# Layer norms moved behind their products, a folded key map, and a written-out tail order

### What does this kernel compute?

```python
def layernorm(x): return (x - mean(x)) / sqrt(var(x) + 1e-5)

x = x + attention16(layernorm(x), ctx, L0_xattn_*)        # 16 heads of 8, softmax, @ Wo + bo
h = layernorm(x)                                          # norm 1
logits = h @ L0_Wr                                        # top 2 of 8 experts
prob = trunc(onehot_weighted(softmax(top2(logits))))      # 0 unless a softmax weight is exactly 1
x = x + square(relu(h @ Ws1)) @ Ws2 + routed(h, prob)
q = layernorm(x) @ L1_Wq + L1_bq                          # norm 2
x = x + softmax(q @ (ctx @ L1_Wk + L1_bk).T) @ (ctx @ L1_Wv + L1_bv)
h = layernorm(x)                                          # norm 3
p = softmax(h @ L1_Ws + L1_bs).T                          # 8 experts choose 256 tokens each
vals, routes = top_k(p, 256)
y = (gelu(h[routes] @ W1 + b1) @ W2 + b2) * vals
x = x + scatter_add(routes, y)
```

### What was edited?

- Norms 1 to 3 are no longer applied to rows ahead of the transpose. PE transposes the residual rows themselves. The weights are centred on the chip by a product with `centre` (identity minus 1/128), which takes the mean out, and the row's scale is multiplied in behind the product: for the hidden part as its square on the output (`gain1`, the power -1 of the variance), for the scores in `scale1`, for the router in `scale2`.
- The query weights and the keys of the second attention are folded into one map per batch (`key_map`, `key_bias`), made once in phase 1. The product and ACT copy of the second queries are gone.
- The row sum of the second softmax comes from ACT's accumulate, in four instructions of one tile instead of one of four tiles; DVE's subtraction goes into ACT's bias.
- The normalised rows that are gathered later are written by POOL (`rows`) instead of DVE.
- Routers of batches 0 and 1 move one phase forward, phases 4 to 6 go away, and the tail order of every engine is written out.
- The filler products change: 10 to 4 ahead of an attention, 20 to 7 (and 4 more, earlier) around the indices, and the tail's counts of 76 behind phase 3 become 15.

The core of the diff, without the lists of buffers and semaphores, the plain moves of code into functions, and the orders of ACT, DVE and POOL, which follow PE's:

```diff
+            def weigh1(t, u, j0, j1):
+                act.wait_ge(sub1_done, u + 1)
+                for j in range(j0, j1):
+                    ins = nc.scalar.activation(p1[:, j], p1[:, j], ACT.Exp, bias=m1[:, t % 2, j:j + 1], scale=-1.0,
+                                               accum_out=den1[:, t % 2, j:j + 1])
+                ins.then_inc(exp1_done, 1)
...
+                    if b == 1 and s == 1:
+                        act.wait_ge(once_ps_done, 5)
+                        nc.scalar.copy(w_c[:], tail2_ps[:, 0:F0 + 2 * E])
+                        nc.scalar.copy(wq1_T[:], tail2_ps[:, P:2 * P]).then_inc(once_done, 1)
+                    if b == 1 and s == 4:
+                        act.wait_ge(once_ps_done, 6)
+                        nc.scalar.activation(key_map[:].rearrange("p b k -> p (b k)"), tail2_ps[:, 0:B * NK], ACT.Copy,
+                                             scale=-1.0).then_inc(once_done, 1)
+                    if b == 1 and s == 6:
+                        act.wait_ge(once_ps_done, 7)
+                        nc.scalar.activation(key_bias[:].rearrange("p b k -> p (b k)"), tail2_ps[:, 0:B * NK], ACT.Copy,
+                                             scale=-1.0).then_inc(once_done, 1)
...
             def transposes(n, b, ps, j0=0, j1=J):
-                src = xrow[:, b % 2, :, 0:D] if n == 3 else xn[:, n]
+                src = xn if n == 0 else res[:, b * J:(b + 1) * J, :]
                 for j in range(j0, j1):
                     ins = pe.transpose(ps[:, j * P:(j + 1) * P], src[:, j, :], ident)
...
                     pe.wait_ge(v8_done, b + 1)
                     if b >= 1:
-                        warm_prep(10)
+                        warm_prep(4)
                         pe.wait_ge(res2_done, b)
                         pe.wait_ge(top0_done, b)
...
+            def residual_T(n, t, u, ps, j0=0, j1=J):
+                pe.wait_ge((None, res1_done, res2_done, res3_done)[n], u + 1)
+                if n == 2 and t == 0:
+                    pe.wait_ge(once_done, 7)
+                elif n == 2 and t < B - 1:
+                    pe.wait_ge(sub2_done, t)
+                transposes(n, t, ps, j0, j1)
+            def hidden(u, j0, j1, ps):
+                cols = slice(j0 * P, j1 * P)
+                pe.wait_ge(xnT_done[1], u + 1)
+                pe.matmul(ps[1][0:F0, cols], w_c[:, 0:F0], xnT[:, 1, cols], start=True, stop=True).then_inc(hid_ps_done, 1)
...
+            def scores1(t, u, j0, j1, ps):
+                pe.wait_ge(xnT_done[2], u + 1)
+                for j in range(j0, j1):
+                    ins = pe.matmul(ps[:, j * NK:(j + 1) * NK], xnT[:, 2, j * P:(j + 1) * P], key_map[:, t, :], start=True, stop=True)
+                ins.then_inc(s1_ps_done, 1)
...
-                        if s == 8:
-                            if ph == B - 1:
-                                warm(10, 1)
-                            if t == B - 1:
-                                if j0 > 0:
-                                    pe.wait_ge(spread_done, 1)
-                                warm(14 if j0 == 0 else 3, 2 if j0 == 0 else 0)
-                            pe.wait_ge(xn_done[1], u + 1)
-                            transposes(1, t, ps[0], j0, j1)
-                        if s == 9:
-                            pe.wait_ge(xnT_done[1], u + 1)
...
+                    if b == 1 and s == 0:
+                        pe.wait_ge(once_done, 4)
+                        pe.wait_ge(centre_done, 1)
+                        pe.wait_ge(ld_ffn, 32)
+                        pe.wait_ge(ld_rt, 48)
+                        pe.matmul(tail2_ps[:, 0:F0], centre[:], w_s1[:], start=True, stop=True)
+                        for n in range(2):
+                            pe.matmul(tail2_ps[:, F0 + n * E:F0 + (n + 1) * E], centre[:], w_r[:, n, :], start=True, stop=True)
+                        pe.matmul(tail2_ps[:, P:2 * P], w_q[:, 1, :], centre[:], start=True, stop=True).then_inc(once_ps_done, 1)
+                    if b == 1 and s == 3:
+                        pe.wait_ge(once_done, 5)
+                        pe.matmul(tail2_ps[:, 0:B * NK], wq1_T[:], k1T[:].rearrange("p b k -> p (b k)"), start=True,
+                                  stop=True).then_inc(once_ps_done, 1)
+                    if b == 1 and s == 5:
+                        pe.wait_ge(once_done, 6)
+                        pe.matmul(tail2_ps[:, 0:B * NK], bq_rows[:], k1T[:].rearrange("p b k -> p (b k)"), start=True,
+                                  stop=True).then_inc(once_ps_done, 1)
+                    if t >= 0 and s == 5:
+                        if ph == B - 1:
+                            warm(4, 1)
+                        project(t, 0, J, tail1_ps)
+                    if t >= 0 and s == 6:
+                        residual_T(1, t, t, tail1_ps[0])
+                    if t >= 0 and s == 7:
+                        hidden(t, 0, J, tail1_ps)
+                        route0(t, 0, J, tail1_ps)
+                    if t >= 0 and s == 9:
...
+                        scores1(t, t, 0, J, tail2_ps)
+                    if t >= 0 and s == 7:
+                        weights1_T(t, 0, J, tail2_ps)
+                    if t >= 0 and s == 8:
+                        attend1(t, t, 0, J, tail2_ps)
+                    if t >= 0 and s == 9:
+                        residual_T(3, t, t, tail2_ps)
+                    if t >= 0 and s == 10:
+                        route1(t, 0, J, tail2_ps)
+                    if ph == B - 1 and s == 8:
+                        spreads(0, 0, 0, J)
+                    if s == 11:
+                        if ph == B - 1:
+                            residual_T(2, B - 2, B - 2, tail2_ps)
                         attend(b, 0)
-                    t = ph - 2
...
-                        if s == layer1_slot(t, 2):
-                            if ph >= B:
-                                warm(3 if j0 == 0 else 2, 1 if ph == B else 5 if j0 == 0 else 7)
-                            pe.wait_ge(xn_done[2], u + 1)
-
-                            if t == 0:
-                                pe.wait_ge(once_done, 4)
-                            elif t < B - 1:
-                                pe.wait_ge(sub2_done, t)
-                            transposes(2, t, ps, j0, j1)
-                        if s == layer1_slot(t, 3):
-                            if ph == B:
-                                warm(3, 1)
-                            pe.wait_ge(xnT_done[2], u + 1)
-                            pe.matmul(ps[:, cols], w_q[:, 1, :], xnT[:, 2, cols], start=True, stop=True).then_inc(q1_ps_done, 1)
-                        if s == layer1_slot(t, 4):
-                            if ph == B:
-                                warm(3, 1)
-                            pe.wait_ge(q1_done, u + 1)
-                            for j in range(j0, j1):
-                                ins = pe.matmul(ps[:, j * NK:(j + 1) * NK], q1T[:, j * P:(j + 1) * P], k1T[:, t, :],
-                                                start=True, stop=True)
-                            ins.then_inc(s1_ps_done, 1)
...
-                    for u, j0, j1, _, ps in units(t) if 0 <= t < B else ():
-                        if s == router1_slot(t, 0):
-                            if ph > B:
-                                warm(12 if (t, j0) == (B - 1, 0) else 6 if t < B - 1 else 2, 3)
-                            pe.wait_ge(xn_done[3], u + 1)
-                            transposes(3, t, ps, j0, j1)
-                        if s == router1_slot(t, 1):
-                            if ph > B:
-                                warm(2 if t == B - 1 else 5, 3)
-                            pe.wait_ge(xnT_done[3], u + 1)
-                            for j in range(j0, j1):
-                                ins = pe.matmul(logits(ps)[:, j, :], xnT[:, 3, j * P:(j + 1) * P], w_r[:, 1, :], start=True, stop=True)
...
-            for u, j0, j1, _, _ in units(B - 1):
-                warm(8 if j0 == 0 else 2, 3)
-                spreads(B - 1, u, j0, j1)
+            (ua, a0, a1, aps, aps1), (ub, b0, b1_, bps, bps1) = units(B - 1)
+            t = B - 2
+            scores1(t, t, 0, J, tail2_ps)
+            attend(B - 1, 1)
+            spreads(1, 1, 0, J)
+            attend(B - 1, 2)
+            weights1_T(t, 0, J, tail2_ps)
+            warm(6, 2)
+            project(ua, a0, a1, aps)
+            attend1(t, t, 0, J, tail2_ps)
+            pe.wait_ge(spread_done, 2)
+            project(ub, b0, b1_, bps)
+            residual_T(1, B - 1, ua, aps[0], a0, a1)
+            residual_T(1, B - 1, ub, bps[0], b0, b1_)
+            hidden(ua, a0, a1, aps)
+            route0(ua, a0, a1, aps)
+            hidden(ub, b0, b1_, bps)
+            route0(ub, b0, b1_, bps)
+            shared(ua, a0, a1, aps)
+            shared(ub, b0, b1_, bps)
+            residual_T(3, t, t, tail2_ps)
+            residual_T(2, B - 1, ua, aps1, a0, a1)
+            scores1(B - 1, ua, a0, a1, aps1)
```

(198 more changed lines are left out.)

423 lines of the change are left out of this document (204 added, 219 removed).

### Where does the old version spend its time?

The page is one execution under the profiler, slowest core; times in us unless marked ns, Lnnn a source line. Parts: engine busy times, 40 slices in busy tenths (PEclk is TensorE's granted clock), DMA queues, the critical chain, the costliest instruction groups (busy, mean ns, idle before and its releaser), DMA issues.

```text
span 256.7 us, 3638 instructions
## 1 busy us (share of the span) xinstructions
PE 214.2 (83%) x1260; PEld 125.6 (49%) x1269; DVE 154.3 (60%) x545; ACT 91.7 (36%) x196; POOL 84.1 (33%) x91
## 2 busy tenths in 40 slices
PE   1797589998799969999999997899877898888860
PEld 0543245335353645357544664564323676777750
DVE  5998836609968999568565846668878171111110
ACT  3151056352441644146502142224673433332330
POOL 2248407000107011102110413030005478888653
PEclk9999999999999999999999999999999999999996
DMA  7501111001100005961100101021001133323322
GB/s 212 175 9 23 46 48 52 20 3 46 36 1 4 0 0 179 323 197 46 42 0 3 43 0 42 0 87 45 0 0 28 29 43 42 46 39 39 41 24 27
DMA packets 15194, 13.09 MB, mean 51 GB/s; under 512 B 3520, under 2 KB 12161, under 8 KB 15169
## 3 DMA queue, kind: packets, MB, share of 16 engines
q1 hardware_dynamic: 11440, 10.17, 12.6%
q0 software_dynamic: 3008, 2.31, 6.8%
q10 hardware_dynamic: 721, 0.30, 0.4%
HBM read 7.99 MB, written 3.21 MB: 44 GB/s over the span
## 4 chain that ended last, share of the span: by engine, by line
PE 36%; DVE 33%; POOL 11%; issue 8%; DMA 5%; ACT 5%; POOLq 1%; DVEq 0%; ACTq 0%
PE psum L907 7%; POOL out L1661 6%; PE psum L820 6%; DVE rden L1290 5%; DVE mrow L1269 5%; DMA out<-pT,idx 4%; DVE xn L1222 4%; DVE stats L1213 3%; DVE pT L1431 3%; POOL pT L1653 2%; PE psum L830 2%; PE psum L889 2%; POOL rstd L1594 2%; PE psum L863 2%; PE psum L932 2%
## 5 line engine op out<-in xcount | busy, mean ns | idle before, releaser
L707 ACT ACTIVATE pT<-psum 103x512 f32<-103x512 f32 (+1 forms) x48 | 28.4, 597 | 45.0 <-PE psum L891 44.9
L820 PE MATMUL psum<-c 128*128 128x512 bf16 x170 | 41.9, 379 | 0.5
L1593 POOL TENSOR_SCALAR ve<-mv 128x4 f32<-128x4 f32 (+1 forms) x19 | 4.4, 229 | 94.5 <-DVE mv L1216 94.5
L1269 DVE TENSOR_REDUCE mrow<-psum 128x4 bf16<-128x308 f32 x64 | 27.4, 469 | 5.1 <-PE psum L863 4.6
L1661 POOL DMA_INDIRECT out<-pT,idx x16 | 25.5, 1595 | 11.7 <-DVE pT L1498 6.5
L1653 POOL DMA_INDIRECT pT<-gather_rows,idx x16 | 17.0, 1060 | 28.8 <-DVE idx L1485 24.5
L1496 DVE TENSOR_TENSOR pT<-psum,b_rows 128x256 f32<-128x256 f32 (+1 forms) x9 | 3.5, 393 | 36.7 <-PE psum L1169 36.7
L820 PEld LDWEIGHTS psum<-c 128*128 128x128 bf16 x179 | 17.1, 99 | 15.9 <-issue 0.6
L863 PE MATMUL psum<-k_stack,q_stack 128*128 128x308 f16 x64 | 16.7, 299 | 7.2 <-DVE mrow L1269 6.8
L668 ACT COPY xnT<-psum 128x512 f32<-128x512 f32 (+1 forms) x19 | 9.8, 517 | 28.2 <-PE psum L830 28.1
L1157 PE MATMUL psum<-xinT,w 128*128 128x256 f32 (+1 forms) x72 | 16.3, 369 | 3.9 <-ACT xinT L776 3.9
(11 more groups left out here) (181 smaller groups left out, 369.4 us busy)
## 6 DMA issues: line engine op xcount, KB each, us to landing
w<-in_L_ffn_W SPq DMA_DIRECT2D x16, 256.0 KB, 5.6
gather_rows<-xrow SPq DMA_DIRECT2D x4, 272.0 KB, 2.1
x<-in_x SPq DMA_DIRECT2D x4, 256.0 KB, 4.1
out<-res SPq DMA_DIRECT2D x4, 256.0 KB, 2.0
q_stack<-q_hi SPq DMA_DIRECT2D x24, 32.0 KB, 1.8
q_stack<-q_lo SPq DMA_DIRECT2D x24, 32.0 KB, 1.8
b_rows<-in_L_ffn_b SPq DMA_DIRECT2D x1, 512.0 KB, 3.4
pT<-gather_rows,idx POOLq DMA_INDIRECT x16, 2.7
```

Source lines behind the costliest of these rows:

```text
L707: nc.scalar.activation(pT[0:n, b % 2, s, :], ST_ps[s % 2][0:n, :], ACT.Exp).then_inc(exp_done, 1)
L820: pe.matmul(bank[b][:, :], ident16, c16[:, 0:4 * P], start=True, stop=True)
L1269: dve.tensor_reduce(mrow[:, b % 2, j, g * GH:(g + 1) * GH], S_ps[u % 2][:, 0:GK].rearrange("p (h k) -> p h k", h=GH), X, ALU.max).then_inc ...
```

### How fast was the old version?

| quantity | value |
|---|---|
| time, median of 3 runs | 261.38 us (259.33 to 261.54) |
| the profiled execution's own time | 258.55 us |
| span of the profiled execution | 256.7 us, granted clock 0.991 |
| PE busy | 214.2 us (83%), 1260 instructions |
| DVE busy | 154.3 us (60%), 545 instructions |
| ACT busy | 91.7 us (36%) |
| POOL busy | 84.1 us (33%) |
| chain that ended last | PE 36%, DVE 33%, POOL 11%, issue 8%, DMA 5%, ACT 5% |

### What was predicted before the run?

DVE and PE were taken to bound the main phases in turns, a serial chain the tail. Tail 6, main phases 1 and index stage 1 sum to 8 us gained, giving 253.5 us, range 247.5 to 260.

### Did it help?

The edit saved 4.0% of the run time.

The changed kernel is faster: the ratio to the kernel before is 0.9597, with a 95% interval of 0.9534 to 0.9661, which is 10.5 us of 260.4, the median of the kernel before in the same group of runs. The median of the changed kernel over four executions is 253.8 us (248.94 to 257.88). One thing is needed to read that number: two of the four took 249 us at a mean granted clock of 0.954 and two took 257.9 us at 0.917, and the ratio rests on the first two. The profiled execution took 249.73 us, with a span of 247.9 us.

What follows compares the result with a forecast made beforehand.

Steps and rivals of the forecast that it cites:

- a tail shorter by 6 us: Behind the last attention product, about 137 to 177 us: shorter norms, query step and order, less 2 us, gain 6 us.
- main phases faster by 1: Main phases: DVE sheds two of three norm applications, POOL takes the third; 2 us gained, less about 1 for weight maps.
- index stage faster by 1: Behind the indices: 20 fillers hold PE 4.32 us on the chain; 7 let the gather decide, gaining about 1 us.
- Each norm: Tail chain: POOL's two steps and DVE's application, 2.4 us per full unit, taken as 1.7 by halves, 5 for three.
- The written-out order: Tail: written-out order and 61 fewer fillers take out waiting behind unneeded work, 2 us by estimate.
- The query step: Tail: the query copy of 0.54 us and its product go, about 1 us gained.
- The 2 us set against these: Tail: scaling by tile, four short exponentials for one and POOL's later row writing before the gather cost 2 us.
- The stated way to the other side: Tail and experts: fewer fillers drop the clock, 10 us of products double, about 264 us; chance of slower 0.08.

### Why was the prediction right, and where its sizes were off?

The forecast was 253.5 us, faster, by a tail shorter by 6 us, main phases faster by 1 and index stage faster by 1. The direction was right, and the chain of norms in the tail is a cause that the runs show. That the total came out so close is luck, in two ways. The median of 253.8 us lies between two executions at 249 us and two at 258, and none took 253.8; the two at 249 us, on which the ratio of 0.9597 rests, gained 10.5 us or more where 8 were forecast. And in the profiled pair the terms missed in both directions: the tail gained 11.03 us for 6, the main phases lost 1.55 for a gain of 1, and the stages from the mask to the end lost 0.4 for a gain of 1.

**Main cause.** The change takes 11.03 us out of the tail behind the last attention product (37.65 to 26.62 us in the profiled executions) because the last batch's serial chain no longer holds its norms and no longer stands behind steps of other batches. Three parts were undone one by one, on the changed kernel with 24 more fillers. With the last batch's three norms put back ahead of their products the tail grew by 9.6 us, of which 7.3 us are waits for POOL and DVE and 1.8 us a clock that fell. With batch 2's last steps put back in front of the last batch's softmax it grew by 8.3 us, part of it lower clock and added fillers. With the query product and its copy put back for the last batch it grew by 2.3 us. These prices can't be added up as shares of the 11.03 us: with all three put back the tail was 44.79 us, 7.1 us longer than before the change, at half clock for 20 us.

The kernel before shows the steps of other batches in its own chain:

```profile
156.06 1.04 DVE res L1235 x4
157.13 0.88 DVE stats L1213 x4
...
161.07 0.24 DVE m L1389
...
162.59 0.48 ACT xnT L668
...
163.12 1.07 PE psum L1086 x8
...
164.89 0.23 ACT lg L755
165.12 0.27 ACT p1T L748
```

From 156.06 to 161.07 us DVE and POOL add batch 2's attention and apply its norm 3. Meanwhile PE makes the last batch's scores:

```profile
157.55 1.40 PE L1058 MATMUL psum<-k1T,q1T 128*128 128x77 f32 x8
```

The first half's are done at 158.22 us and all of them at 158.95, so 2.1 to 2.9 of these 5.0 us are delay; in the changed kernel DVE takes the first scores up 0.3 us after their end. From 162.59 to 165.12 us the chain goes through batch 2 once more, by the copy, router and logits, before the last batch's weights are copied. One more piece comes before the first norm, and no run undid it: DVE's first addition to the last batch's rows came 5.89 us behind the reciprocal (143.75 us), behind batch 1's router shares and batch 2's softmax, and comes 4.25 us behind it in the changed kernel (143.66 us), 1.64 us sooner.

**Tail by 6 us: right mechanism, too small.** Each norm was put at 1.7 us, as POOL's two steps and DVE's application for a half. Undone, the norms cost 2.4 us each on average (7.3 over three): 2.55 for norm 1, where POOL's two powers of 0.72 us for the two halves queue behind each other, 3.25 for norm 2, where DVE adds and measures both halves before it writes the first, and 1.5 for norm 3. The written-out order was a rough 2 us, taken as waiting behind fillers. The fillers were not the cost: with the kernel before thinned to the new filler counts the tail grew from 37.65 to 41.21 us. The cost was that other batches came first, in the pieces above. The query step was put at 1 us and cost 1.2 us for each of two halves. The 2 us set against these for scalings, short exponentials and POOL's rows did not show in the changed kernel's chain: the first gather is released by DVE's indices, not by the rows.

**Main phases by 1 us: missed.** The reciprocals that DVE takes of each batch's first softmax sums show it: the distance from the first to the third shrank from 53.96 to 50.72 us. DVE had less to do (14.91 instead of 18.78 us busy from 80 to 100 us), and fillers are not the reason, as the kernel before with thinned fillers still has 53.96. But the first reciprocal came 1.2 us later, and the last phase, from the third to the last batch's, grew from 25.80 to 29.41 us. PE idles 2.35 us for a PSUM bank there and then runs at half clock; with 8 fillers in that idle stretch the phase took 27.79 us. The other 2 us are put down to work that used to come in phase 4 and later and now stands there, which no run isolates. Net +1.55 us.

**Index stage by 1 us: gained and given back.** The first scatter came 1.87 us sooner behind the mask, and the kernel before with thinned fillers shows the same 1.9 us. From there to the end the changed kernel took 2.25 us more. That stage is a chain of gathers and scatters on POOL, and it lay between 53.5 and 55.8 us in all eight kernels; what sets its length within that was not settled.

**The stated way to the other side, a lower clock, came true in part.** It was priced as 10 us of doubled products. The clock did fall, twice, and the kernel with 24 more fillers won back 4.1 us by holding it; it took 244.46 us, a ratio of 0.9377. So the low clock reduced the gain and did not reverse it. Thinning the fillers without the rest of the change made the kernel before 0.5% slower (ratio 1.0053). The Trainium skill, in "TensorE: Matmul & The Clock Gate", section "What's actually happening", says that the low clock is the default state and that activity releases it. The trace agrees: with nothing changed but the 24 fillers, the granted clock read 1.00 from 128 to 134 us and from 152 to 160 us, where it had read 0.72, 0.69 and 0.50.

### What carries over to other kernels?

In a serial tail, move a row's scale and mean behind the product, so that the slow statistics run beside the transposes, and look in DVE's program order for another batch's steps ahead of the critical one. Price such steps from the moment at which the critical input stands ready, not by their length in the chain. Count the chain by halves: a shared engine that serves both pays twice. After such a cut, look at the clock column again. Fillers may be what keeps the products at full speed, in the old kernel as in the new one, and each belongs in the new waits, not where the old ones stood.

### What did the runs show of the hardware?

In the changed kernel's tail the granted clock fell to 1.2 GHz with no idle stretch over 0.7 us in the 10 us before it, at a PE that was recorded as busy for 1.39 to 2.00 of every 2 us, with small products. Sixteen fillers of 512 columns, spread over that stage and the following ones, held it at 2.4 GHz. Busy time in the profile did not tell whether the clock would hold.

POOL's row writing took 798 ns for a tile of 128x128, where DVE in the kernel before took about 280 (1.12 us for four). It does not stand in the changed kernel's chain:

```profile
L1758 POOL TENSOR_SCALAR xrow<-res,mv,rstd 128x128 f32<-128x128 f32 x8 | 6.3, 798 | 0.0
```
